# Sampling attention: keys and values prepared two sequences ahead, and a fifth of the one-hots made by ScalarE

## The edit

The buffers of keys and values become four, and projection, high part, rest, lower parts and shifted copy of a sequence are done two steps ahead. The middle part's conversion goes from GpSimd to ScalarE. Of the five pieces of one-hots of a sequence the first is made by ScalarE, as relu(1 - (token - place)^2), in two halves of 1024 columns and two passes each, spread over the step ahead. The diff, cut:

```diff
@@ buffers and counters
+    BY_ACT = 1
...
-    kvs = [arena.take(3 * GT, BF16) for _ in range(2)]
+    kvs = [arena.take(3 * GT, BF16) for _ in range(GB)]
...
-    kvx = core.counter("a1_kvx", 32 * GB)
+    kvx = [core.counter(f"a1_kvx{i}", 16 * GB) for i in range(2)]
...
-    hot = core.shared_counter("att_ex", GB * NK, G)
+    hot = core.shared_counter("att_ex", GB * (NK - BY_ACT), G)
+    sq = core.counter("a1_sq", GB * 2 * BY_ACT)
+    hota = core.counter("a1_hota", GB * BY_ACT)
...
@@ pool: split_kv, step and start
-            p.wait_ge(kvd.sem, kvd.at(g, b + 1))
             k4 = parts(b)
-            nc.gpsimd.tensor_tensor(k4[:, 1, 0], kvr, ones[:, 0:1].to_broadcast([P, 2 * P]), ALU.mult).then_inc(kvl.sem, 1)
             p.wait_ge(kvl.sem, kvl.at(g, 2 * b + 1))
             nc.gpsimd.tensor_tensor(k4[:, 2, 0], kvr, k4[:, 1, 0], ALU.subtract).then_inc(kvl.sem, 1)
...
+            if more(g, b + 3):
+                turn_in(g, b + 3)
             if more(g, b + 2):
-                turn_in(g, b + 2)
-            if more(g, b + 1):
-                split_kv(g, b + 1)
+                split_kv(g, b + 2)
...
@@ sp: step
-            if more(g, b + 1):
-                shift_kv(g, b + 1)
             if more(g, b + 2):
+                shift_kv(g, b + 2)
                 spread_places(g, b + 2)
...
@@ pe: sample, step and start
             if m == 0:
-                t.wait_ge(kvx.sem, kvx.at(g, 32 * (b + 1)))
+                t.wait_ge(kvx[b % 2].sem, kvx[b % 2].at(g, 32 * (b // 2 + 1)))
             if m % 2 == 0:
                 t.wait_ge(gc.sem, gc.at(g, c - 3))
-                t.wait_ge(hot.sem, hot.at(g, c + 1))
+                k = m // 2
+                if k < BY_ACT:
+                    t.wait_ge(hota.sem, hota.at(g, b * BY_ACT + k + 1))
+                else:
+                    t.wait_ge(hot.sem, hot.at(g, b * (NK - BY_ACT) + k - BY_ACT + 1))
...
-                if m == 1 and more(g, b + 1):
-                    project_kv(g, b + 1)
+                if m == 1 and more(g, b + 2):
+                    project_kv(g, b + 2)
...
         project_kv(0, 0)
+        project_kv(0, 1)
...
@@ act: high_part and three new functions
-            a.wait_ge(gat.sem, gat.at(g, (b - 1) * OCTS))
+            a.wait_ge(gat.sem, gat.at(g, (b - 3) * OCTS))
             nc.scalar.activation(parts(b)[:, 0, 0], bank[6][:, 0:2 * P], ACT.Copy).then_inc(kvh.sem, 1)
+
+        def middle_part(g, b):
+            a.wait_ge(kvd.sem, kvd.at(g, b + 1))
+            nc.scalar.activation(parts(b)[:, 1, 0], kvr, ACT.Copy).then_inc(kvl.sem, 1)
+
+        def halves(b, k, half):
+            at = k * PIECE + half * (PIECE // 2)
+            return hots[b % 2][:, at:at + PIECE // 2]
+
+        def squares(g, b, k, half):
+            if half == 0:
+                a.wait_ge(landed[b % 2][k].sem, landed[b % 2][k].at(g, 16 * (b // 2 + 1)))
+            nc.scalar.activation(halves(b, k, half), halves(b, k, half), ACT.Square, bias=token, scale=-1.0) \
+                .then_inc(sq.sem, 1)
+
+        def hits(g, b, k, half):
+            a.wait_ge(sq.sem, sq.at(g, 2 * (b * BY_ACT + k) + half + 1))
+            ins = nc.scalar.activation(halves(b, k, half), halves(b, k, half), ACT.Relu, bias=ones[:, 0:1], scale=-1.0)
+            if half == 1:
+                ins.then_inc(hota.sem, 1)
...
@@ act: step and start
-            if more(g, b + 1):
-                high_part(g, b + 1)
+            if more(g, b + 2):
+                high_part(g, b + 2)
             copy_values(g, b, 0)
+            if more(g, b + 1):
+                squares(g, b + 1, 0, 0)
             copy_values(g, b, 1)
+            if more(g, b + 2):
+                middle_part(g, b + 2)
+            if more(g, b + 1):
+                squares(g, b + 1, 0, 1)
...
             copy_values(g, b, 2)
+            if more(g, b + 1):
+                hits(g, b + 1, 0, 0)
...
             copy_values(g, b, 3)
+            if more(g, b + 1):
+                hits(g, b + 1, 0, 1)
...
         high_part(0, 0)
+        middle_part(0, 0)
+        high_part(0, 1)
+        middle_part(0, 1)
...
+        for half in range(2):
+            squares(0, 0, 0, half)
+        for half in range(2):
+            hits(0, 0, 0, half)
...
@@ dve: step and start
             key_products(g, b, 0)
-            if more(g, b + 1):
-                rest_part(g, b + 1)
-                onehot(g, b + 1, 0)
+            if more(g, b + 2):
+                rest_part(g, b + 2)
...
-                if more(g, b + 1):
+                if k >= BY_ACT and more(g, b + 1):
                     onehot(g, b + 1, k)
...
         rest_part(0, 0)
+        rest_part(0, 1)
...
-        for k in range(NK):
+        for k in range(BY_ACT, NK):
             onehot(0, 0, k)
```

More of the change, by code:

```diff
@@ L715, in parts @@
     def parts(b):
-        return kvs[b % 2].rearrange("p (s i n) -> p s i n", s=3, i=2)
+        return kvs[b % GB].rearrange("p (s i n) -> p s i n", s=3, i=2)
     def load(s):
@@ L770, in pool @@
         turn_in(0, 1)
+        turn_in(0, 2)
         split_kv(0, 0)
+        split_kv(0, 1)
         step(0, 0)
@@ L776, in sp @@
     def sp(s):
-        s.wait_ge(kzero, 2)
+        s.wait_ge(kzero, GB)
         def shift_kv(g, b):
             s.wait_ge(kvl.sem, kvl.at(g, 2 * (b + 1)))
-            s.dma_start(parts(b)[0:MOST, :, 1], parts(b)[1:MOST + 1, :, 0]).then_inc(kvx.sem, 16)
-            s.dma_start(parts(b)[MOST:P - 1, :, 1], parts(b)[MOST + 1:P, :, 0]).then_inc(kvx.sem, 16)
+            s.dma_start(parts(b)[0:MOST, :, 1], parts(b)[1:MOST + 1, :, 0]).then_inc(kvx[b % 2].sem, 16)
+            s.dma_start(parts(b)[MOST:P - 1, :, 1], parts(b)[MOST + 1:P, :, 0]).then_inc(kvx[b % 2].sem, 16)
         def spread_places(g, b):
@@ L801, in sp @@
         spread_places(0, 0)
+        shift_kv(0, 1)
         spread_places(0, 1)
@@ L853, in sample @@
             if m == 0:
-                t.wait_ge(kvx.sem, kvx.at(g, 32 * (b + 1)))
+                t.wait_ge(kvx[b % 2].sem, kvx[b % 2].at(g, 32 * (b // 2 + 1)))
             if m % 2 == 0:
                 t.wait_ge(gc.sem, gc.at(g, c - 3))
-                t.wait_ge(hot.sem, hot.at(g, c + 1))
-            k5 = kvs[b % 2].rearrange("p (s i k e) -> p s i k e", s=3, i=2, k=2)
+                k = m // 2
[3 more added lines that the diff above has]
+                    t.wait_ge(hot.sem, hot.at(g, b * (NK - BY_ACT) + k - BY_ACT + 1))
+            k5 = kvs[b % GB].rearrange("p (s i k e) -> p s i k e", s=3, i=2, k=2)
             for j in range(8):
@@ L917, in act @@
         a.wait_ge(w_in, 48)
-        a.wait_ge(kzero, 2)
+        a.wait_ge(kzero, GB)
         def copy_q(g, b):
@@ L967, in step @@
                 return
+            if more(g, b + 2):
+                high_part(g, b + 2)
+            copy_values(g, b, 0)
             if more(g, b + 1):
-                high_part(g, b + 1)
-            copy_values(g, b, 0)
+                squares(g, b + 1, 0, 0)
             copy_values(g, b, 1)
+            if more(g, b + 2):
+                middle_part(g, b + 2)
+            if more(g, b + 1):
+                squares(g, b + 1, 0, 1)
             if b % 2 == 0 and more(g, b + 2):
@@ L979, in step @@
             copy_values(g, b, 3)
+            if more(g, b + 1):
+                hits(g, b + 1, 0, 1)
+        a.wait_ge(set_, 1)
         copy_q(0, 0)
         high_part(0, 0)
+        middle_part(0, 0)
+        high_part(0, 1)
+        middle_part(0, 1)
         copy_qn(0, 0)
```

## The program it belongs to

```python
loc_x = mod(ref + off + loc, sign_lens)          # fractional place of each sample
ix = ((loc_x / (key_len - 1) * 2 - 1 + 1) * key_len - 1) / 2
x0 = floor(ix); dx = ix - x0; i0 = int(x0); i1 = i0 + 1
sk = 0.5 * ((1 - dx) * gather_pad0(Kh, i0) + dx * gather_pad0(Kh, i1))
sv = 0.5 * ((1 - dx) * gather_pad0(Vh, i0) + dx * gather_pad0(Vh, i1))
scores = einsum('bhqd,bhqkd->bhqk', Qh / sqrt(HD), sk)
ctx = einsum('bhqk,bhqkd->bhqd', softmax(scores), sv)
```

## Where the time went without the edit

| what | value |
|---|---|
| time, median of 3 runs | 2919.96 us (2915.26 to 2923.53) |
| the profiled execution's own time | 2911.52 us |
| its span | 2909.7 us |
| sampling matmuls (L863), first and last start | 405.2 and 862.1 us |
| in 520 to 640 us: VectorE busy | 110.34 of 120 us |
| in 520 to 640 us: TensorE, GpSimd, ScalarE busy | 97.87, 46.26, 25.26 us |

### Its profile

One profiled execution on the slowest core, in us unless ns is written; L12 is line 12 of the kernel. 1 busy time (PEld: TensorE's weight loads), 2 busy tenths in 40 slices (PEclk: granted clock), 3 DMA queues, 4 the chain that ended last, 5 costly groups with the idle time before them and its releaser, 6 DMA issues.

```text
span 2909.7 us, 67644 instructions
## 1 busy us (share of the span) xinstructions
PE 1996.3 (69%) x21992; PEld 1611.6 (55%) x21993; DVE 1587.1 (55%) x4478; ACT 926.5 (32%) x2717; POOL 1172.3 (40%) x1231
## 2 busy tenths in 40 slices
PE   3999857887882795599999964955333275877760
PEld 2666647787772464377777753643222144766650
DVE  3666569999975334655555554445565651222225
ACT  2333212221222242356666621312222113444430
POOL 1000123333335444222222223221677763777771
PEclk9999868888885898599999975985555578898985
DMA  2000035665543122000000031112111333333326
GB/s 84 1 0 1 6 124 194 199 210 194 190 158 127 48 72 85 16 1 0 0 0 0 0 134 49 34 43 83 44 49 49 89 95 87 104 96 97 98 54 260
DMA packets 149020, 231.02 MB, mean 79 GB/s; under 512 B 32815, under 2 KB 109163, under 8 KB 147243
## 3 DMA queue, kind: packets, MB, share of 16 engines
q1 hardware_dynamic: 123747, 181.87, 19.8%
q0 software_dynamic: 25088, 46.59, 4.8%
HBM read 172.82 MB, written 60.02 MB: 80 GB/s over the span
## 4 chain that ended last, share of the span: by engine, by line
PE 39%; issue 19%; DVE 14%; POOL 14%; ACT 6%; DMA 4%; SPq 2%; DVEq 1%; POOLq 0%; ACTq 0%
POOL m_sorted_x L1985 8%; POOL m_y L2008 4%; ACT scratch L1435 3%; PE psum L2138 3%; PE psum L1324 2%; PE psum L2132 2%; PE psum L432 2%; PE psum L2158 2%; PE psum L1333 2%; PE psum L1349 2%; PE psum L453 2%; PE psum L1377 2%; PE psum L863 2%; DVE scratch L2477 2%; DVE scratch L1055 1%
## 5 line engine op out<-in xcount | busy, mean ns | idle before, releaser
L1985 POOL DMA_INDIRECT m_sorted_x<-scratch x352 | 342.7, 973 | 128.5 <-issue 103.7
L2454 DVE COPY scratch<-psum 88x512 f32<-88x512 f32 (+2 forms) x156 | 107.3, 688 | 419.6 <-PE psum L2145 414.1
L2008 POOL DMA_INDIRECT m_y<-xnT,scratch x224 | 220.2, 983 | 220.2 <-ACT xnT L2250 142.7
L863 PE MATMUL psum<-scratch 128*128 128x32 bf16 x7680 | 218.6, 179 | 69.7 <-issue 34.2
L1220 POOL TENSOR_TENSOR scratch<-scratch 128x1024 f32<-128x1024 f32 x64 | 121.4, 1897 | 351.9 <-DVE scratch L1268 351.9
L863 PEld LDWEIGHTS psum<-scratch 128*128 128x128 bf16 x7680 | 214.1, 97 | 79.9 <-issue 70.0
L2138 PE MATMUL psum<-scratch,xnT 128*128 x784 | 187.6, 384 | 89.1 <-issue 60.9
L2008 POOL DMA_INDIRECT m_y<-scratch x200 | 196.6, 983 | 95.8 <-issue 47.9
L1435 ACT ACTIVATE scratch<-psum,scratch 128x128 f32<-128x128 f32 x512 | 179.7, 376 | 136.1 <-DVE scratch L1261 136.1
L2138 PEld LDWEIGHTS psum<-scratch,xnT 128*128 128x128 f32 x784 | 134.8, 209 | 116.6 <-issue 106.6
L2158 PE MATMUL psum<-scratch 88*128 (+2 forms) x1248 | 174.2, 284 | 26.7 <-DVE scratch L2454 9.3
(11 more groups left out here) (334 smaller groups left out, 4901.3 us busy)
## 6 DMA issues: line engine op xcount, KB each, us to landing
scratch<-a_places SPq DMA_DIRECT2D x160, 512.0 KB, 6.4
scratch<-m_sorted_x SPq DMA_DIRECT2D x432, 65.0 KB, 1.8
scratch<-m_y SPq DMA_DIRECT2D x16, 1024.0 KB, 5.6
scratch<-in_m_up SPq DMA_DIRECT2D x1, 5808.0 KB
m_sorted_x<-scratch POOLq DMA_INDIRECT x352
m_sorted_x<-in_m_pad SPq DMA_DIRECT2D x83, 65.0 KB, 2.5
scratch<-scratch SPq DMA_DIRECT2D x32, 168.0 KB, 2.6
scratch<-in_ctx SPq DMA_DIRECT2D x2, 2048.0 KB, 12.0
```

The costliest lines, as they stand in the source:

```text
L863: ins = nc.tensor.matmul(sampled[c % 4][:, h * 4 * DH:(h + 1) * 4 * DH], hots[b % 2][:, at:at + P], k5[:, s, :, :, h * DH:(h + 1) * DH], s ...
L1985: nc.gpsimd.indirect_dma_start(out=sorted_x, out_offset=bass.IndirectOffsetOnAxis(ap=index[i][:, n:n + 1], axis=0), in_=staged[i][:, n * R ...
L2008: nc.gpsimd.indirect_dma_start(out=y_rows, out_offset=bass.IndirectOffsetOnAxis(ap=y_index[q][:, i:i + 1], axis=0), in_=ys[q % RING][:, i ...
L2454: nc.vector.tensor_copy(hTs[u % 2][0:rows], bank[6 + u % 2][0:rows, :]).then_inc(hc.sem, 1)
```

## Forecast, written ahead of the run

The prediction took VectorE to bound the changed stage, busy 110 of 120 us. About 13 us for the loop plus some 4 us at the start, less 5 us for TensorE catching up, gave 2931 us, range 2903 to 2954.

## Measured

The kernel now needs 0.96% more time.

| what | before | after |
|---|---|---|
| time, median of 4 runs | 2921.74 us (2915.26 to 2926.27) | 2949.66 us (2945.70 to 2952.24) |
| ratio, 95% interval | | 1.0096 (1.0072 to 1.0120) |
| span of the profiled execution | 2909.7 us | 2946.2 us |
| the stage's first memset to the first sampling matmul | 364.9 to 405.3 us: 40.4 us | 368.5 to 417.5 us: 49.0 us |
| first to last sampling matmul | 405.3 to 862.1 us: 456.8 us | 417.5 to 894.1 us: 476.6 us |

The kernel became 27.9 us slower. The stage accounts for all of it: its start grew by 8.6 us and its sampling stretch by 19.8 us, 28.4 us together.

A forecast was written before the change was run, and what follows sets the result against it.

The forecast's parts named there:

- VectorE bounds the stage: In the changed stage VectorE is busy 110 of 120 us; TensorE's 30 us of shifted-copy waits are mostly slack.
- VectorE sheds: VectorE no longer makes the first piece of one-hots, advancing it 0.66 to 0.75 us per sequence, at most 24 us.
- A half piece: ScalarE's pass over a half of 1024 columns, estimated at 1.0 to 1.3 us from 384 and 688 ns for smaller ones.
- The loop: ScalarE's last half piece waits behind the fourth values copy: next first sampling 2.9 us later, reaching VectorE's rest through the context sum.
- The size of the loop: Per four steps, two light ones lose 2 us or so and shed 0.7, two heavy ones gain 0.5: about +13 us.
- the sum: Net loop cost over light and heavy steps: +1.3 x 16 - 0.5 x 16 = +13 us.
- A credit of 5 us: Taken off the forecast because TensorE, now rarely stopped by the shifted copy, may catch up.
- the forecast's own first step: VectorE bounds the changed stage, so TensorE's 30 us of waits for the shifted copy are mostly slack.
- The start, 4 us: At the stage's start, ScalarE's four passes and one more round of high part and rest add some 4 us.
- The rival: TensorE absorbs the delay, VectorE stays the only bound, 0.7 us gained per sequence: about 2900 us; chance of faster 0.22.
- These three terms: Forecast terms for the stage: +13 us for the loop, some 4 us for the start, less 5 us for TensorE catching up.

## Looking back

### Why the change made the kernel slower, and where the prediction held

The main cause is the place of ScalarE's half piece in the chain of the next sequence. TensorE may start a sequence only when its first piece of one-hots is whole, and ScalarE's last pass over it stands behind the copy of the fourth piece's values of the sequence before. TensorE waited 88.3 us for it, and VectorE, which bounds the stage, waited 51.9 us for the high part (ScalarE's bf16 copy of projected keys and values, made behind the copy of TensorE's context sum), where it had waited 18.7 us. The sampling stretch grew from 456.8 to 476.6 us. With ScalarE's one-hots alone the stretch was 479.3 us; with the preparation ahead alone 458.7 us; with the same four passes used for the second piece, needed one projection and one context sum later, 462.9 us. So needing ScalarE's piece later took away 13.7 of the 19.8 us; how the other 6.1 us divide between ScalarE's load and late places is not shown. The rest is the start of the stage, 8.6 us longer: 3.6 us in the run with the one-hots alone, 5.1 us in the run with the preparation alone.

Two of every four steps, 0 and 1, carry extra work of VectorE on the places of a whole group; steps 2 and 3 are light. The steps of the forecast, which was 2931 us (2903 to 2954) against 2949.66 measured:

- VectorE bounds the stage and TensorE's waits for the shifted copy are slack. This held: with the preparation ahead alone those waits were gone and the stretch was 458.7 us against 456.8.
- VectorE sheds 0.66 to 0.75 us per sequence, at most 24 us. This was near: its busy time in the stretch fell by 26.3 us.
- A half piece costs ScalarE 1.0 to 1.3 us. This held: 1.146 us in the mean. The Trainium skill ("ScalarE: Activation LUTs", Rules for kernel authors) sends relu and other simple arithmetic to VectorE, "up to about 3× faster in bf16" per element. The traces agree: relu over a whole piece takes ScalarE two halves, 2.29 us, and VectorE's compare over the same columns 0.75 us when nothing disturbs it. ScalarE needs two such passes, so 4.6 us replace 0.75 us.
- The loop: the first sampling 2.9 us later, then projection, context sum, context copy, exponentials, high part, and VectorE's rest, which was said to wait already. The links are there in the timelines, but two of their sizes were not. The wait of 1.09 us that was read as already there belongs to the head of a step 0 (1.1 to 1.9 us); in the other three steps VectorE had waited 0.35 us. And TensorE was not as late as forecast, but slower: in one step 3 compared with its counterpart, projection started 2.1 us later against VectorE's score reduction, and projection and sum then took 4.64 us in place of 3.34, with a granted clock of 0.50 in their first part, behind 2.20 us of idle time, where it had been 1.00. No term stood for that. Taking the context copy out of the chain freed the high part (13.5 us of waiting in place of 51.9) and gained nothing in the stretch, as VectorE then waited 40.6 us for the output projection behind the same late piece.
- The size of the loop is the step that failed: the sum had 13 us, and the stretch grew by 19.8. Both heavy steps of a four were said to cover it and gain 0.5 us each. Step 1 did (17.5 to 16.9 us, and 0.35 us of waiting for the high part as before), but step 0 grew from 16.8 to 17.9 us: its extra work stands at its end, so it shelters the head of step 1, while its own head follows a light step and takes the full delay (2.44 us of waiting, 1.44 before). It waits a further 1.94 us for its fourth sampled piece, behind a query projection that ScalarE's added passes and the late start hold up. The light steps grew by 1.2 and 1.8 us, 1.3 had been assumed. A full four grew by 3.5 us where the sum had 1.6.
- A credit of 5 us for TensorE catching up. This was wrong: nothing came back, since TensorE's freed waits had been slack by the forecast's own first step.
- The start, 4 us, for ScalarE's four passes and one more round of high part and rest. It measured 3.6 us for the one-hots and 5.1 us for the preparation. The two extra memsets, 1.35 us each, stand ahead of the layernorm's powers on GpSimd and were left out of the sum.
- The rival, that TensorE absorbs the delay and every sequence gives its 0.7 us: this came about in step 1 alone.

The direction was right, and so were the links of the chain. The sizes were not: the stage was forecast to lose 12 us (13 for the loop, 4 for the start, less 5) and lost 28.4, and the rise of 27.9 us in the median was forecast at 11. These three terms err the same way, and the measured time lies 4 us below the upper end of a range 51 us wide.

What stays open is why the kernel with the second piece, whose VectorE is busy 33 us less than before (376.9 against 410.1), still needs 462.9 us. Its VectorE waited 39.5 us and its ScalarE 36.8 us for places to land. With the places issued ahead of the shifted copies these waits were shorter and the stretch was 476.5 us, with the second shifted copy landing after 7.7 us in place of 3.1.

### What to carry to other kernels

Work moved to an idle engine is priced by where its last instruction stands in that engine's list and by who needs it first, not by the engine's busy share: ScalarE was busy 21% of the stretch before the change and 48% after it, and still became what TensorE waited for. Give a borrowed engine the piece with the latest deadline. When steps differ, ask for each delay which work stands behind it: extra work at the end of a step covers the head of the next one, not its own. And a pause of TensorE can cost more than its length: here the projection and sum behind 2.20 us of idle time ran in part at the lower clock and took 4.64 us in place of 3.34.

### What the runs showed that was not expected

A small transfer landed much later when its place in SyncE's list changed. In the changed kernel, with the spreading of the places issued ahead of the shifted copies and all else as it was, the shifted copy of 168 KB landed 6.9 us (median) after its issue in place of 2.5 us, and the one of 22.5 KB behind it 7.4 us in place of 2.3. They stood behind five transfers of 512 KB. The steady steps of the stage became no longer by it. And four memsets of 128x1536 bf16 on GpSimd, two more than before, took 5.40 us, directly in the way of the layernorm.
